# A recurrence of a Runge-Kutta scan and a GRU: linear sums in PSUM, gate inputs added by TensorE, the candidate in a bank of its own

### What is the reference?

```python
def cell(h, x):                                   # L1, GRU, D = 256, batch 16
    i_r, i_z, i_n = jnp.split(x @ W_ih + b_ih, 3, axis=-1)
    h_r, h_z, h_n = jnp.split(h @ W_hh + b_hh, 3, axis=-1)
    r = jax.nn.sigmoid(i_r + h_r)
    z = jax.nn.sigmoid(i_z + h_z)
    n = jnp.tanh(i_n + r * h_n)
    return (1.0 - z) * n + z * h

def _derivative(q, p, drive, coupling, bias):     # L2, N = 256, batch 16
    dq = q - q ** 3 / 3.0 - p + drive + jnp.tanh(q) @ coupling.T + bias
    dp = EPSILON * (q + ALPHA - BETA * p)
    return dq, dp

def _rk4_step(q, p, drive, coupling, bias):       # 4 derivatives a step
    ...
    q_next = q + DT / 6.0 * (dq1 + 2 * dq2 + 2 * dq3 + dq4)
    p_next = p + DT / 6.0 * (dp1 + 2 * dp2 + 2 * dp3 + dp4)
    return jnp.clip(q_next, -20, 20), jnp.clip(p_next, -20, 20)
```

### Which lines change?

- The linear sums, r * h_n and the lost part of h move from SBUF to one PSUM bank (bank 3). VectorE begins the sums itself from p and the scaled drive; the three copies of p that ScalarE scaled and the GpSimd sum of them go.
- The inputs of the reset and update gates are kept as an fp16 high and low part, and TensorE adds them to the gates' products, by an identity matrix; VectorE's two additions go, and ScalarE takes the gates' tanh from PSUM. Both gates share bank 2. The candidate's product has bank 7.
- The update gate's products all run after stage 2. ScalarE makes z instead of 1 - z; VectorE makes z * h and (z - 1) * n in stage 3, and h is their difference, at the start of the next step, ahead of the clip. The low part of h moves from GpSimd to VectorE.
- The order of VectorE's work inside the stages changes; the terms of p are paired by GpSimd as each becomes ready, and GpSimd's additions to SEQ wait for the first pair.
- Before the loop, each gate's input is copied by ScalarE (high) and then VectorE (low), and the sum of x and bias moves from VectorE to GpSimd.

```diff
+        reset_psum = bank[2][:, 0:SLOT]
+        update_psum = bank[2][:, SLOT:2 * SLOT]
+        cand_psum = bank[7][:, 0:SLOT]
+        linear = bank[3][:, 0:4 * SLOT].rearrange("p (s n) -> p s n", s=4)
+        reset_times = bank[3][:, 4 * SLOT:5 * SLOT]
+        lost_part = bank[3][:, 5 * SLOT:6 * SLOT]
...
+                def gate_inputs(dst, tau, j0):
+                    for half in range(2):
+                        mm(dst, identity16[:], gates_in[:, bass.ds(tau * (8 * B) + (4 * half + j0) * B, SLOT)], start=(half == 0), stop=False, skip_group_check=True)
+
                 def reset_products(tau):
+                    at_least(pe, update_tanh_ready, tau)
+                    gate_inputs(reset_psum, tau, 0)
                     pe.wait_ge(h_split_ready, tau + 1)
...
-                def update_products(j):
+                def update_products(tau):
+                    pe.wait_ge(reset_tanh_ready, tau + 1)
+                    gate_inputs(update_psum, tau, 2)
...
                         if g and s == 1:
                             candidate_products(t + 2)
-                            update_products(0)
                         if g and s == 2:
-                            update_products(1)
+                            update_products(t + 2)
...
-                def scale_p(t):
-                    act.wait_ge(p_state_ready, t + 1)
-                    for i in range(3):
-                        x = activation(p_scaled[:, i], p_state[:], ACT.Copy, scale=stage_rows[1 + i][0])
...
                         if s == 3 and g:
+                            tanh_update(t + 2)
                             candidate(t + 2)
-                            tanh_update(t + 2)
-                            minus_z(t + 2)
-                        if s == 3 and prep:
-                            scale_p(t + 1)
+                            make_update(t + 2)
...
                 def step(t, p, g, prep):
-                    if g:
-                        h_low(t + 1)
+                    if prep:
+                        if not g:
+                            pool.wait_ge(h_ready, t + 3)
+                        pool.wait_ge(p_terms_ready, 2 * t + 1)
+                        tensor_tensor(p_pairs[:, 0], p_terms[:, 0], p_terms[:, 2], ALU.add)
+                        add_h(t + 1)
+                        make_drive(t + 1)
...
                     add_q(t, p)
                     if prep:
-                        pair_p(t)
-                        sum_p(t)
-                    if g:
-                        add_candidate(t + 2)
-                    if prep:
-                        make_starts(t + 1)
+                        pool.wait_ge(p_terms_ready, 2 * t + 2)
+                        tensor_tensor(p_pairs[:, 1], p_terms[:, 1], p_terms[:, 3], ALU.add).then_inc(p_pairs_ready, 1)
+                        pool.wait_ge(p_pairs_ready, t + 1)
+                        tensor_tensor(p_sum[:], p_pairs[:, 0], p_pairs[:, 1], ALU.add).then_inc(p_sum_ready, 1)
...
                 def first_part(t, p, g, has_new_h=True):
 
-                    stt(linear_start[:, 0], p_state[:], stage_rows[0][0], drive_scaled[:, 0])
+                    if has_new_h:
+                        new_h(t + 1)
                     dve.wait_ge(q_state_ready, t * 4 + 1)
                     V.tensor_scalar(q_clipped[:, p], q_state[:, 0], CLAMP, -CLAMP, ALU.min, ALU.max).then_inc(q_clipped_ready, 1)
-                    if has_new_h:
-                        new_h(t + 1)
+                    start_linear(0).then_inc(start0_ready, 1)
                     tanh_low(t, 0)
+                    dve.wait_ge(q_squared_ready, t * 4 + 1)
                     dve.wait_ge(q_clipped_ready, t + 1)
-                    add_linear(0, 0, q_clipped[:, p], linear_start)
-                    dve.wait_ge(q_squared_ready, t * 4 + 1)
                     stt(cubic[:, 0], q_squared[:, 0], CLAMP * CLAMP, q_clipped[:, p], ALU.min, ALU.mult).then_inc(cubic_ready, 1)
-                    dve.wait_ge(cubic_ready, t * 4 + 1)
+                    dve.wait_ge(start0_ready, t + 1)
+                    add_linear(0, 0, q_clipped[:, p]).then_inc(linear0_ready, 1)
+                    if g:
+                        h_low(t + 1)
+                    dve.wait_ge(linear0_ready, t + 1)
                     make_stage_base(t, 0)
+                    start_linear(1)
                     update_q(t, 0)
 
-                    dve.wait_ge(starts_ready, t + 1)
-                    add_linear(1, 0, q_clipped[:, p], linear_start)
-                    add_linear(2, 0, q_clipped[:, p], linear_start)
-                    add_linear(3, 0, q_clipped[:, p], linear_start)
+                    start_linear(2)
+                    dve.wait_ge(q_psum_ready, t * 4 + 2)
+                    add_linear(1, 0, q_clipped[:, p])
+                    start_linear(3)
                     tanh_low(t, 1)
                     cubic_term(t, 1)
-                    if g:
-                        add_reset(t + 2, p)
                     dve.wait_ge(cubic_ready, t * 4 + 2)
                     make_stage_base(t, 1)
+                    add_linear(2, 0, q_clipped[:, p])
+                    add_linear(3, 0, q_clipped[:, p])
+                    update_q(t, 1)
 
                 def last_part(t, p, g, prep):
 
-                    update_q(t, 1)
-                    add_linear(2, 1, q_state[:, 1], linear)
-                    add_linear(3, 1, q_state[:, 1], linear)
+                    dve.wait_ge(q_state_ready, t * 4 + 3)
+                    add_linear(2, 1, q_state[:, 1])
+                    add_linear(3, 1, q_state[:, 1])
...
                         candidate_input(t + 2, p)
+                    add_linear(3, 2, q_state[:, 2])
                     update_q(t, 2)
 
-                    add_linear(3, 2, q_state[:, 2], linear)
-                    if g:
-                        add_update(t + 2, p)
...
                     if g:
                         keep_part(t + 2)
+                        lose_part(lost_part_ready)
                     update_q(t, 3)
```

More of the change, by code:

```diff
@@ L81, in cond_resid_kernel @@
         SEQ = sb("SEQ", [128, (T + 1) * SLOT])
-        GI = sb("GI", [128, T * 96])
+        gates_in = sb("gates_in", [128, T * 8 * B], FP16)
+        cand_all = sb("cand_all", [128, T * SLOT])
         seq = SEQ[:].rearrange("p (s k b) -> p s k b", k=KC, b=B)
-        gi4 = GI[:].rearrange("p (t j b) -> p t j b", j=6, b=B)
-        x_all = GI[:, 0:B * N].rearrange("p (b n) -> p b n", b=B)
+        gates_in4 = gates_in[:].rearrange("p (t w j b) -> p t w j b", w=2, j=4, b=B)
+        cand_all3 = cand_all[:].rearrange("p (t j b) -> p t j b", j=2, b=B)
+        x_all = cand_all[:].rearrange("p (b n) -> p b n", b=B)
         identity = sb("identity", [128, 128])
@@ L142, in cond_resid_kernel @@
         q_clipped = sb("q_clipped", [128, 2, SLOT])
-        gi_row = sb("gi_row", [128, 2, 6 * B])
+        cand_row = sb("cand_row", [128, 2, SLOT])
         tanh_hi = sb("tanh_hi", [128, 2, 32], FP16)
         tanh_lo = sb("tanh_lo", [128, 2, 32], FP16)
-        q_squared = sb("q_squared", [128, 2, 32])
         cubic = sb("cubic", [128, 2, 32])
+        q_squared = sb("q_squared", [128, 2, SLOT])
         stage_base = sb("stage_base", [128, 2, 32])
-        linear = sb("linear", [128, 4, 32])
-        linear_start = sb("linear_start", [128, 4, 32])
-        p_scaled = sb("p_scaled", [128, 3, 32])
         p_terms = sb("p_terms", [128, 4, 32])
@@ L211, in cond_resid_kernel @@
         first_loaded = sem("first_loaded")
-        update_sum_ready = sem("update_sum_ready")
+        start0_ready = sem("start0_ready")
+        linear0_ready = sem("linear0_ready")
         gate_bias_ready = sem("gate_bias_ready")
-        gi_even_copied = sem("gi_even_copied")
-        gi_odd_copied = sem("gi_odd_copied")
+        gi_act_copied = sem("gi_act_copied")
+        gi_dve_copied = sem("gi_dve_copied")
         gi_ready = sem("gi_ready")
@@ L221, in cond_resid_kernel @@
         h_split_ready = sem("h_split_ready")
-        new_part_ready = sem("new_part_ready")
+        first_lost_ready = sem("first_lost_ready")
+        lost_part_ready = sem("lost_part_ready")
         gru_start_ready = sem("gru_start_ready")
@@ L522, in l1_input_products @@
                 def l1_input_products(c):
-                    for j in range(6):
-                        at_least(pe, gi_even_copied if j % 2 == 0 else gi_odd_copied, c * 3)
+                    for place, j in enumerate((0, 1, 2, 3, 5, 4)):
+                        if place < 5:
+                            at_least(pe, gi_dve_copied, c * 5 + (place - 4))
+                        else:
+                            at_least(pe, gi_act_copied, c)
                         for k in range(KC):
@@ L534, in _ @@
                 pe.wait_ge(weights16_ready, 4)
-                pe.wait_ge(gi_even_copied, 12)
-                pe.wait_ge(gi_odd_copied, 12)
+                pe.wait_ge(gi_act_copied, 4)
+                pe.wait_ge(gi_dve_copied, 20)
```

(95 more changed lines are left out.)

85 lines of the change are left out of this document (27 added, 58 removed).

### Where does the old version spend its time?

How to read it: one execution, slowest core, us unless ns; L and a number is a source line. 1 busy time by engine, 2 the same in 40 slices (tenths; PEclk the granted TensorE clock), 3 DMA queues, 4 the chain that set the end, 5 groups by cost and what they waited for, 6 DMA issues and landing times.

```text
span 1318.1 us, 57446 instructions
## 1 busy us (share of the span) xinstructions
PE 1021.1 (77%) x19697; PEld 769.1 (58%) x19697; DVE 1029.3 (78%) x5528; ACT 852.4 (65%) x4511; POOL 544.9 (41%) x1488
## 2 busy tenths in 40 slices
PE   2888888888967777777777777777777769888987
PEld 1444444433456666666666666666666646766666
DVE  0788888883279999999999999999999537776774
ACT  1688888872256766666666666666666417776674
POOL 2456666652034443444444444434444234443440
PEclk9999999995955555555555555555555567887786
DMA  8000000000000000000000000000000000000000
GB/s 312 11 1 2 2 2 2 2 2 0 0 3 0 0 0 0 0 0 0 0 0 0 0 0 0 0 0 0 0 0 0 1 0 5 12 8 8 8 12 13
DMA packets 10854, 13.48 MB, mean 10 GB/s; under 512 B 6036, under 2 KB 8728, under 8 KB 10648
## 3 DMA queue, kind: packets, MB, share of 16 engines
q1 hardware_dynamic: 10792, 12.67, 2.8%
HBM read 10.57 MB, written 2.10 MB: 10 GB/s over the span
## 4 chain that ended last, share of the span: by engine, by line
DVE 43%; PE 31%; ACT 14%; issue 9%; POOL 1%; DMA 1%; DVEq 1%; SPq 1%; ACTq 0%; POOLq 0%
DVE bank L1208 7%; DVE stage_base L1208 6%; DVE linear L1208 6%; DVE cubic L1208 6%; PE bank L462 5%; PE bank L630 4%; PE bank L526 3%; ACT q_squared L816 3%; DVE tanh_lo L1237 3%; DVE negmax L1152 3%; PE bank L660 3%; ACT tanh_hi L814 3%; DVE h_tile L1208 2%; ACT probs_t L745 2%; PE bank L441 2%
## 5 line engine op out<-in xcount | busy, mean ns | idle before, releaser
L543 PE MATMUL bank<-tanh_hi,coupling_parts 128*128 128x16 f16 x6144 | 248.4, 175 | 146.1 <-ACT tanh_hi L814 146.1
L543 PEld LDWEIGHTS bank<-tanh_hi,coupling_parts 128*128 128x128 bf16 x6144 | 204.1, 105 | 172.6 <-ACT tanh_hi L814 172.4
L557 PE MATMUL bank<-h_split,w_hh_parts 128*128 128x16 f16 x4608 | 205.4, 175 | 37.5 <-POOL h_split L1038 37.4
L1152 DVE TENSOR_REDUCE negmax<-bank 128x2 f32<-128x512 f32 x256 | 170.3, 688 | 58.9 <-PE bank L441 58.2
L557 PEld LDWEIGHTS bank<-h_split,w_hh_parts 128*128 128x128 bf16 x4608 | 175.9, 104 | 49.8 <-POOL h_split L1038 46.2
L814 ACT ACTIVATE tanh_hi<-bank 128x32 f16<-128x32 f32 x512 | 98.2, 192 | 147.4 <-DVE bank L1208 147.4
L745 ACT ACTIVATE probs_t<-bank 128x512 f32<-128x512 f32 x256 | 149.0, 601 | 17.0 <-PE bank L446 16.1
L559 PE MATMUL bank<-h_split,w_hh 128*128 128x16 f16 x1536 | 154.1, 174 | 0.0
L1108 POOL TENSOR_TENSOR qk_rstd<-qk_mean,minus_half 128x32 f32<-128x32 f32 x16 | 86.9, 5429 | 129.4 <-DVE qk_mean L1366 129.4
L549 PE MATMUL bank<-tanh_lo,coupling 128*128 128x16 f16 x2048 | 135.2, 177 | 0.0
L1208 DVE SCALAR_TENSOR_TENSOR bank<-bank,stage_base 128x32 f32<-128x32 f32 x512 | 102.3, 200 | 35.4 <-PE bank L549 11.0
(11 more groups left out here) (167 smaller groups left out, 2759.0 us busy)
## 6 DMA issues: line engine op xcount, KB each, us to landing
mask_rows<-in_cond_rows_dram SPq DMA_DIRECT2D x4, 512.0 KB, 8.0
SEQ<-in_x_seq_dram SPq DMA_DIRECT2D x1, 2048.0 KB, 15.3
out_dram<-v_batch SPq DMA_DIRECT2D x16, 128.0 KB, 1.7
GI<-in_x_cbn_dram SPq DMA_DIRECT2D x3, 512.0 KB, 8.1
w_hh_sb<-in_w_hh_dram SPq DMA_DIRECT2D x1, 768.0 KB
w_ih_sb<-in_w_ih_dram SPq DMA_DIRECT2D x1, 768.0 KB
w_qkv_sb<-in_w_qkv_dram SPq DMA_DIRECT2D x1, 768.0 KB
GI<-in_x_cbn_dram SPq DMA_DIRECT2D x2, 256.0 KB, 4.3
```

Of the source, the lines that this page charges most:

```text
L543: mm(bank[s % 2][:, m * B:(m + 1) * B], coupling_parts[:, part, k, m * 128:(m + 1) * 128], tanh_hi[:, s % 2, k * B:(k + 1) * B], start=(pa ...
L557: mm(dst, w_hh_parts[:, part, k, columns], h_split[:, k, 0], start=(first and k == 0 and part == 0), stop=False, skip_group_check=True)
L1152: nc.vector.tensor_reduce(negmax0[:, u % 2, :, j], bank[i % 3][:].rearrange("p (c k) -> p c k", c=KC), AXIS_X, ALU.max, negate=True).then_ ...
```

### How long did it take before?

| | us |
|---|---|
| median of 3 executions | 1322.82 |
| lowest, highest | 1317.32, 1336.23 |
| profiled execution, its own time | 1319.99 |
| its span | 1318.1 |

### What was expected?

VectorE's queue was taken to bound the recurrence. Stages of 1.29, 1.19, 1.19 and 1.25 us sum to 4.92, 0.26 less a step, times 127 steps 33 us; forecast 1289 us, range 1262 to 1312.

### What happened to the run time?

Run time went down by 3.9%.

| | before | after |
|---|---|---|
| median, us | 1326.38 | 1272.89 |
| lowest, highest, us | 1317.32, 1336.23 | 1270.86, 1281.51 |
| profiled execution's own time, us | 1319.99 | 1274.74 |
| its span, us | 1318.1 | 1273.0 |

The time after is 0.961 of the time before (95% interval 0.952 to 0.969): about 52 us less. Both medians are now of four executions; the 1322.82 us given ahead of the prediction was of three. The spans of the two profiled executions differ by 45.1 us.

A forecast was written before the change was run, and what follows sets the result against it.

The forecast's parts named there:

- The stages: In each recurrence step, stage 0 falls from 1.43 to 1.29 us, stages 1 and 2 to 1.19; stage 3 becomes 1.25.
- Stage 3: Last stage of each recurrence step: the lost part, between kept part and update, adds 0.06 us, giving 1.25.
- The two gate sums moved to TensorE: In the recurrence, the two gate sums leave VectorE's queue for TensorE; no separate size was given.
- GpSimd's work running later: In the recurrence, GpSimd operations that stay begin later, so fewer VectorE operations meet them; no separate size was given.
- The rival, that operations on the same bank do not overlap: In-place bank operations, some 19 a step, cost 0.10 us more each, half hidden: about 1410 us; slower had chance 0.10.
- The projection before the recurrence: Ahead of the loop, bound by TensorE: it keeps its time, since the additional copies fit its gaps.

### Why was the prediction right, and which terms were mis-sized?

The main cause: in the kernel before, GpSimd held up VectorE's operations that read two SBUF tiles, on the path from one value of q to the next. The change took three operations off GpSimd, let others run later and moved VectorE's sums into PSUM. The recurrence, the loop over both scans, shrank from 669.9 to 625.7 us, 44.2 of the 45.1 us between the two profiled spans. Leaving three GpSimd operations out of the kernel before, with nothing else changed but the waits for them, gave 25.6 us. Putting the sums of the changed kernel back into SBUF lost 27.4 us: two such operations took 0.49 us beside GpSimd, and two in the same place of the changed kernel, with their sums in PSUM, take 0.28. The two numbers are not shares of the 44.2; the second is what the bank is worth in the new order.

The traces show it operation by operation. Between 500 and 900 us of the kernel before, four VectorE operations of each step with both inputs in SBUF, 304 in all, were held: h, two of the three linear operations of stage 1, and the base of stage 2. Each began while a GpSimd operation ran and ended 0.044 to 0.053 us after that one ended. In the changed kernel no VectorE operation with two SBUF inputs begins beside GpSimd in this stretch, and those with one input from PSUM that do take 0.175 to 0.197 us.

The Trainium skill states the rule under SBUF — State Buffer, "Who interferes with whom": a VectorE instruction with two SBUF inputs contends with a GpSimd instruction that reads SBUF, and one with at most one SBUF input, outside the modes that use both ports, does not. This case agrees: 0.49 us for two with both inputs in SBUF, 0.28 for two with one input in PSUM, both beside GpSimd additions.

Point by point:

- **The stages.** A stage is the time from one write of q into its bank to the next; four make a step. The prediction put stages 0 to 3 at 1.29, 1.19, 1.19 and 1.25 us after the change, down from 1.43, 1.31, 1.25 and 1.19. An ordinary step measured 1.28, 1.19, 1.19 and 1.20. The first three are right within 0.01 us. For stage 2 the prediction named no operation. The trace shows one: its base (the cubic term plus the linear sum) took 0.25 us beside GpSimd's sum of two pairs, and takes 0.19 beside the sum of one now that the linear sum lies in PSUM. With the sums back in SBUF it took 0.21 there.
- **Stage 3 was mis-sized.** The prediction let the new product (the lost part of h) lengthen stage 3 by 0.06 us, to 1.25; it measured 1.20. The write of q begins 0.32 us after its base there, against 0.30 before, with two operations between them instead of one.
- **The turn of the loop was left out.** The prediction multiplied one ordinary step, 5.18 us, by 127. The mean step before was 5.25: VectorE's loop holds four steps, and every fourth step its turn lengthens stage 1 from 1.32 to 1.59. After, the turn falls into stage 2 and costs 0.18 (1.37 instead of 1.19). That is 0.27 against 0.18 every fourth step, 0.02 us a step. The step fell by 0.35 in the mean where 0.26 was forecast, hence 44 us rather than 33. Of these 0.09, the turn is 0.02; the other 0.07 is the ordinary step, 5.18 to 4.85, and 0.05 of that is stage 3.
- **The two gate sums moved to TensorE were listed beside what helps, without a price; as work in VectorE's queue they were worth nothing.** Two added VectorE operations at their places in the changed kernel left the recurrence at 625.0 us. VectorE was busy there, but not late.
- **GpSimd's work running later was named too; it matters mostly with sums in SBUF.** In the kernel before, moving the additions later alone gave 15.8 us. In the changed kernel, moving them early again cost 3.3 us.
- **The rival, that operations on the same bank do not overlap (1410 us), did not happen.** Two operations that read and write the bank took 0.28 us together, as two did in SBUF with GpSimd idle.
- **The projection before the recurrence kept its time**, as forecast: 45.05 us before, 45.01 after.

Between the kernel before with three GpSimd operations left out and the changed kernel lie another 18.6 us, 0.15 us a step: in ordinary steps 0.08 in stage 0 and 0.06 in stage 2, less 0.01 in stage 3, and 0.02 by the turn of the loop. The 0.06 of stage 2 is the base held beside GpSimd, as above. In stage 0, 0.05 is again the base, which in that kernel met GpSimd's making of h's low part and took 0.24 us. The other 0.03 is a later start of the base; there tanh begins 0.07 us later than in the changed kernel, behind ScalarE's fourth copy of p. These parts are read from the rows. No run isolated them, nor the moving of h ahead of the clip.

The medians differ by more than the recurrence (about 52 us against 44). The rest was not traced to a cause. What precedes the recurrence differs between executions: the recurrence's first write of q came between 363.4 and 384.8 us in eight profiles, and in the latest of them the granted TensorE clock of the first 100 us was 0.86 of full speed instead of 1.00.

### What carries over to other kernels?

Before giving GpSimd small elementwise work to relieve VectorE, look at which VectorE operations with two SBUF inputs stand beside it on the critical path; each can be held to the end of GpSimd's operation, so a long one costs more, and a row of VectorE's pays again and again. Running sums that VectorE alone reads and writes can lie in a spare PSUM bank: an operation takes 0.19 us there against 0.18 in SBUF, and GpSimd's timing no longer moves it. Size a loop by its mean step, not by one step, since the turn of the loop is in no ordinary step.

### What did the runs show of the hardware that was not expected?

- A VectorE operation that meets a GpSimd operation did not run in full after it. Before, h began 0.07 us after the start of a GpSimd operation that ended at 802.78 and was done at 802.84, 0.06 behind it, although it takes 0.18 alone. The delay can be worked out from that: the held operation ended about 0.05 us after GpSimd's (0.044 to 0.053 in all 304 cases counted above), and one whose usual end is later than that kept its usual time. In a row, VectorE finished one such operation for each GpSimd operation, 0.21 us apart, instead of one every 0.10.
- Where both began almost together, GpSimd was the one that took longer. In the kernel before, VectorE's base of stage 0 began 0.003 us ahead of GpSimd's low part of h: the base took its usual 0.19 us, and GpSimd 0.30; 0.05 us ahead of the base, in the kernel with less GpSimd work, the same operation took GpSimd 0.24, and the base took 0.24.
- One such VectorE operation for each of GpSimd's, with operations from PSUM between them, cost 0.026 us a step, not the 0.15 to 0.3 that was expected.
- Two VectorE operations added to a queue that is busy over nine tenths of the recurrence cost no time at all. They stood where the queue waits for a result of its own: the base began 0.89 us after the write of q, and the next p 0.31 after it, with and without them.
